# Third and last attention of an eight-stage block: weights and two contexts loaded in the stage in front, first K and V as plain fp32 products, output bias added at another place

### Which function is being tuned?

```python
q = n(x) @ wq + wq_b;  k = ctx @ wk + wk_b;  v = ctx @ wv + wv_b      # ctx: 8 x 375 x 256, 16 heads of 16
attn = softmax(q @ k.T / 4 + neg)                                     # neg: the mask, third attention only
attn = attn * group_prob                                              # third attention only
x = x + tanh(g) * ((attn @ v) @ wo + wo_b)
```

### What was edited?

A class `Early` holds one tile with the four weights, two contexts, the biases and, for the third attention, the first group probabilities and mask. It is allocated ahead of the stage in front and loaded there: in the shift feed-forward behind its own loads, in the sparse feed-forward in two of its three down-weight buffers when these are free. In `narrow_attention` batch 0's K and V become plain fp32 products of the raw tiles; TensorE makes both K pieces ahead of the transposes of the normalized rows; ScalarE, no longer VectorE, evacuates these transposes; it rounds context 1 early, and scales the output bias.

```diff
+class Early:                       # places(): w[k,q,v,o], raw[2] padded to 378, qb, kb, vb, ob, group, mask
+    def load_weights(self, sp):
+        for n, z in self.weights:
+            sp.dma_start(w[n], z.rearrange("(c p) n -> p c n", p=P)).then_inc(self.loaded, 16)
+    def load_rest(self, sp):       # two contexts, four biases, group[0], mask[0]
...
 narrow_attention
-    first = [("K", 0, 0), ("Q", 0, 0), ("K", 1, 0), ("Q", 1, 0), ("V", 0, 0), ("V", 1, 0)]
+    first = [("K", 0, 0), ("K", 1, 0), ("Q", 0, 0), ("Q", 1, 0), ("V", 0, 0), ("V", 1, 0)]
 sync
-                if b > 1:
-                    sp.wait_ge(ctx_low, b - 1)
+                if b == 2:
+                    sp.wait_ge(piece_ready, place["V", 1, 0] + 1)
+                else:
+                    sp.wait_ge(ctx_low, b - 2)
-            load_context(0)
...
-            load_context(1)
-            sp.dma_start(wos, wo.rearrange("(c p) n -> p c n", p=P)).then_inc(w_loaded["o"], 16)
 gpsimd
             pool.wait_ge(norm.xn_done, B)
-            low_context(0)
...
+            pool.wait_ge(early.loaded, early.all_loaded)
             if grouped:
                 negate_mask(0)
             low_context(1)
-            pool.wait_ge(small_loaded, 64)
-            pool.tensor_scalar(obs, obs, tg[0:T, gate:gate + 1], None, ALU.mult).then_inc(biased, 1)
-            pool.wait_ge(biased, 1)
+            pool.wait_ge(bias_scaled, 1)
             pool.tensor_tensor(x[:], x[:], obs.unsqueeze(1).to_broadcast([T, B, D]), ALU.add).then_inc(biased, 1)
 tensor
+                        if b == 0:
+                            mm = pe.matmul(ps[:, 0:EVEN], w_raw["k"][:, c, P * arg:P * arg + P],
+                                           raw_padded[0][:, c, 0:EVEN], start=(c == 0), stop=(c == DC - 1))
+                            continue
... (V of batch 0 alike)
-            pe.wait_ge(evened, 4)
-            norm.tensor(pe)
+            pe.wait_ge(early.loaded, early.all_loaded)
+            pe.wait_ge(padded, 1)
             for j, p in enumerate(first):
-                if p == ("K", 0, 0):
-                    pe.wait_ge(w_low["k"], 1)
                 if p == ("Q", 0, 0):
+                    norm.tensor(pe)
                     pe.wait_ge(wq_scaled, 1)
                     pe.wait_ge(norm.evacuated, DC)
                 if p == ("V", 0, 0):
-                    pe.wait_ge(w_low["v"], 1)
 vector (evacuate K, K; low_weights("k") between, or ahead of the rows where all rows wait for rstd; then Q, Q)
-            low_weights("k")
-            low_weights("v")
-            norm.vector_turned(dve)
+                if n == 1:
+                    low_weights("v")
 scalar
-            high_context(0)
             high_weights("k")
+            act.mul(w_raw["q"], w_raw["q"], SCALE).then_inc(wq_scaled, 1)
...
+            high_context(1)
             high_weights("v")
+            act.mul(obs, obs, tg[0:T, gate:gate + 1]).then_inc(bias_scaled, 1)
             act.activation(warm, zero, ACT.Exp)
+            for n in range(2 * DC):
+                k, c = n // 2, n % 2
+                act.wait_ge(norm.turned, n + 1)
+                act.copy(xs[:, c, 4 * k * T:4 * (k + 1) * T].rearrange("p (b t) -> p b t", b=4), norm.banks[n]
+                         ).then_inc(norm.evacuated, 1)
...
             high_queries(0)
-            high_context(1)
 shift_ffn, behind its own loads
+            early.load_weights(sp)
+            early.load_rest(sp)
 sparse_ffn
-        down_w = [m.sb(f"down{u}", [P, IC, D]) for u in range(DOWN)]
+        down_w = [early.shared[:, u * IC * D:(u + 1) * IC * D].rearrange("p (c d) -> p c d", c=IC) for u in range(2)]
+        down_w.append(m.sb("down2", [P, IC, D]))
... (behind its last store)
+            sp.wait_ge(y_ready, BLOCKS - 2)
+            early.load_weights(sp)
+            sp.wait_ge(y_ready, BLOCKS - 1)
+            early.load_rest(sp)
```

More of the change, by code:

```diff
@@ L229, in tensor, with __init__, places, take @@
             mm.then_inc(self.turned, 1)
-def narrow_attention(nc, st, phase, io, wq, wk, wv, wo, qb, kb, vb, ob, group=None, mask=None, gate=0, next_twice=False, spare=None):
+class Early:
+    PAD = 378
+    WORDS = 4096
+    GROUPED = 4096 + 736
+    def __init__(self, nc, ctx, name, io, wq, wk, wv, wo, qb, kb, vb, ob, group=None, mask=None):
+        self.words = self.WORDS if group is None else self.GROUPED
+        self.shared = ctx.enter_context(nc.sbuf_tensor(f"{name}_early", [P, self.words], F32))
+        self.io, self.weights, self.biases = io, (("k", wk), ("q", wq), ("v", wv), ("o", wo)), (qb, kb, vb, ob)
+        self.group, self.mask = group, mask
+        self.loaded = nc.alloc_semaphore(name=f"{name}_early_loaded")
+        self.all_loaded = 16 * (10 if group is None else 12)
+    def places(self):
+        arena, at = self.shared, 0
+        def take(rows, words, dt=F32):
+            nonlocal at
+            view = arena[0:rows, at:at + words]
+            at += words
+            return view if dt == F32 else view.bitcast(dt)
+        w = {n: take(P, DC * D).rearrange("p (c n) -> p c n", c=DC) for n, z in self.weights}
+        raw = [take(P, DC * self.PAD).rearrange("p (c s) -> p c s", c=DC) for u in range(2)]
+        qbs, kbs, vbs, obs = take(P, DC), take(P, DC), take(P, D), take(T, D)
+        gp = mk = None
+        if self.group is not None:
+            gp, mk = take(T, S2), take(T, S2, I32)
+            at += at % 2
+        assert at <= self.words
+        return w, raw, qbs, kbs, vbs, obs, gp, mk
+    def load_weights(self, sp):
+        w = self.places()[0]
+        for n, z in self.weights:
+            sp.dma_start(w[n], z.rearrange("(c p) n -> p c n", p=P)).then_inc(self.loaded, 16)
+    def load_rest(self, sp):
+        w, raw, qbs, kbs, vbs, obs, gp, mk = self.places()
+        qb, kb, vb, ob = self.biases
+        for b in range(2):
+            sp.dma_start(raw[b][:, :, 0:S2], self.io["ctxT"][:, b].rearrange("(c p) s -> p c s", p=P)
+                         ).then_inc(self.loaded, 16)
+        for z, t in ((kb, kbs), (qb, qbs)):
+            sp.dma_start(t, z.rearrange("(c p) -> p c", p=P), allow_slow_non_contiguous=True).then_inc(self.loaded, 16)
+        sp.dma_start(vbs, broadcast_rows(vb, P)).then_inc(self.loaded, 16)
+        sp.dma_start(obs, broadcast_rows(ob, T)).then_inc(self.loaded, 16)
+        if self.group is not None:
+            sp.dma_start(gp, self.group[0]).then_inc(self.loaded, 16)
+            sp.dma_start(mk, self.mask[0]).then_inc(self.loaded, 16)
@@ L235, in narrow_attention @@
+def narrow_attention(nc, st, phase, early, gate=0, next_twice=False, spare=None):
     x, ident, tg, banks = st["x"], st["ident"], st["tanh_g"], st["banks"]
@@ L241, in narrow_attention @@
     SCALE = 0.25
-    ctxT = io["ctxT"]
+    ctxT, group, mask = early.io["ctxT"], early.group, early.mask
     grouped = group is not None
@@ L248, in heads_of @@
         return [(8 * (i // 2) + 2 * j + i % 2, j) for j in (2 * (n % 2), 2 * (n % 2) + 1)]
-    first = [("K", 0, 0), ("Q", 0, 0), ("K", 1, 0), ("Q", 1, 0), ("V", 0, 0), ("V", 1, 0)]
-    first_bank = [7, 6, 5, 4, 7, 6]
+    first = [("K", 0, 0), ("K", 1, 0), ("Q", 0, 0), ("Q", 1, 0), ("V", 0, 0), ("V", 1, 0)]
+    first_bank = [7, 5, 6, 4, 7, 6]
     later = {8: ("Q", 0, 1), 16: ("Q", 1, 1)}
@@ L272, in narrow_attention @@
         rounded_words = 4 * DC * D + 4 * DC * PAD + 4 * DC * EVEN + 4 * DC * 2 * T
-        m = Memory(nc, ctx, st, phase, words=(ARENA if spare is None else 38400) - rounded_words)
-        w_raw = {n: m.sb(f"w_raw_{n}", [P, DC, D]) for n in "kvq"}
+        m = Memory(nc, ctx, st, phase, words=(ARENA if spare is None else 38400) - rounded_words - early.words)
+        w_raw, raw_padded, qbs, kbs, vbs, obs, gp0, mk0 = early.places()
+        raw = [z[:, :, 0:S2] for z in raw_padded]
+        wos = w_raw["o"]
         w_parts = {n: [m.rounded(f"w{n}_{k}", [P, DC, D]) for k in ("high", "low")] for n in "kv"}
-        wos = m.sb("wo", [P, DC, D])
-        raw = [m.sb(f"raw{u}", [P, DC, S2]) for u in range(2)]
         kvT = [[m.rounded(f"kvT{u}_{k}", [P, DC, PAD]) for k in ("high", "low")] for u in range(2)]
@@ L289, in narrow_attention @@
         total, inv = m.sb("total", [T, 2, H]), m.sb("inv", [T, 2, H])
-        qbs, kbs, qmask = m.sb("qb", [P, DC]), m.sb("kb", [P, DC]), m.sb("qmask", [P, 2])
+        qmask = m.sb("qmask", [P, 2])
         qbm = m.sb("qbm", [P, DC])
-        vbs, obs = m.sb("vb", [P, D]), m.sb("ob", [T, D])
         zero, warm = m.sb("zero", [P, 1]), m.sb("warm", [P, 1])
         if grouped:
-            gp = [m.sb(f"gp{u}", [T, KEYS]) for u in range(2)]
-            mk = [m.sb(f"mk{u}", [T, KEYS], I32) for u in range(2)]
+            gp = [gp0, m.sb("gp1", [T, KEYS])]
+            mk = [mk0, m.sb("mk1", [T, KEYS], I32)]
             neg = [m.sb(f"neg{u}", [T, KEYS]) for u in range(2)]
@@ L303, in narrow_attention @@
         group_loaded = [m.sem(f"group_loaded{u}") for u in range(2)]
```

(100 more changed lines are left out.)

### What did one profiled run look like?

The page is one execution under the profiler, slowest core; times in us unless marked ns, Lnnn a source line. Parts: engine busy times, 40 slices in busy tenths (PEclk is TensorE's granted clock), DMA queues, the critical chain, the costliest instruction groups (busy, mean ns, idle before and its releaser), DMA issues. The chain is left out here.

```text
span 1295.9 us, 23722 instructions
## 1 busy us (share of the span) xinstructions
PE 1161.5 (90%) x8549; PEld 882.3 (68%) x8549; DVE 816.3 (63%) x1970; ACT 664.2 (51%) x1543; POOL 513.2 (40%) x527
## 2 busy tenths in 40 slices
PE   3999999999999779777999974999999589999877
PEld 2777777777777527555677763888888467777545
DVE  6655555645644344676787755766666567777686
ACT  3344544455554332225667641666666157766575
POOL 1355654556555300028788863010000541461132
PEclk9999999999999879787999975999999879999997
DMA  7000000000000115130011024999995360000000
GB/s 194 1 14 12 3 11 13 1 13 1 1 1 1 36 42 159 39 97 23 24 33 38 12 93 142 374 379 378 366 333 181 101 174 14 16 12 2 2 8 22
DMA packets 81459, 109.03 MB, mean 84 GB/s; under 512 B 9664, under 2 KB 57168, under 8 KB 81344
## 3 DMA queue, kind: packets, MB, share of 16 engines
q1 hardware_dynamic: 79568, 102.93, 24.5%
q0 software_dynamic: 1776, 4.59, 1.2%
HBM read 102.91 MB, written 4.59 MB: 83 GB/s over the span
## 5 line engine op out<-in xcount | busy, mean ns | idle before, releaser
L907 POOL TENSOR_SCALAR a_arena<-a_arena 112x487 f32<-112x487 f32 x128 | 192.7, 1517 | 175.4 <-DVE a_arena L1124 175.4
L1213 ACT ACTIVATE a_arena<-banks,a_arena 112x487 f32<-112x487 f32 x128 | 84.3, 663 | 192.0 <-DVE a_arena L1118 192.0
L1118 DVE TENSOR_REDUCE a_arena<-banks 112x2 f32<-112x974 f32 x64 | 75.0, 1172 | 100.0 <-PE banks L995 100.0
L397 POOL TENSOR_TENSOR a_arena<-a_arena 112x375 f32<-112x375 f32 x128 | 114.5, 920 | 24.2 <-ACT a_arena L704 24.0
L513 PE MATMUL banks<-ident,a_arena 112*126 112x112 f32 x768 | 106.2, 275 | 12.8 <-POOL a_arena L397 10.3
L513 PEld LDWEIGHTS banks<-ident,a_arena 112*126 112x126 f32 x768 | 77.6, 144 | 47.3 <-issue 27.3
L2094 DVE TENSOR_TENSOR f_up_low<-f_arena,f_up_high 128x1024 fp32r<-128x1024 f32 x80 | 95.8, 1219 | 9.6 <-ACT f_up_high L2266 9.6
L712 ACT COPY a_arena<-banks 126x336 f32<-126x336 f32 x128 | 56.1, 438 | 72.8 <-PE banks L513 72.8
L2266 ACT CAST f_up_high<-f_arena 128x1024 fp32r<-128x1024 f32 x84 | 84.2, 1056 | 8.4 <-DMA f_arena<-in_L_ffn_w1T 7.8
L2150 POOL DMA_INDIRECT f_arena<-f_rows,f_arena x21 | 20.2, 961 | 171.1 <-PE banks L2188 156.8
L93 PE MATMUL banks<-a_wv_high,a_kvT_high 128*122 128x512 f32 (+1 forms) x224 | 85.6, 382 | 1.9 <-DVE a_kT_low L1070 1.9
(11 more groups left out here) (345 smaller groups left out, 2914.9 us busy)
## 6 DMA issues: line engine op xcount, KB each, us to landing
f_arena<-in_L_ffn_w1T SPq DMA_DIRECT2D x42, 512.0 KB, 7.8
f_arena<-in_L_ffn_w3T SPq DMA_DIRECT2D x42, 512.0 KB, 8.9
f_arena<-in_L_ffn_w2T SPq DMA_DIRECT2D x21, 1024.0 KB, 9.7
a_arena<-in_ctxT SPq DMA_DIRECT2D x24, 375.0 KB, 5.5
a_arena<-in_ctx SPq DMA_DIRECT2D x16, 375.0 KB
f_y<-f_arena SPq DMA_DIRECT2D x19, 128.0 KB, 7.6
a_arena<-in_L_xattn_Wkv SPq DMA_DIRECT2D x2, 1024.0 KB, 10.0
a_arena<-in_fside_BxSxS SPq DMA_DIRECT2D x8, 164.1 KB, 2.3
```

The costliest lines, as they stand in the source:

```text
L397: op = pool.tensor_tensor(z, z, gp[u], ALU.mult)
L907: pool.tensor_scalar(z, z, inv[:, n % 4, s:s + 1], None, ALU.mult).then_inc(p_ready, 1)
L1118: dve.tensor_reduce(negmax[:, n % 4, :], banks[0:T, 0:2, 0:KEYS], AX, ALU.max, negate=True).then_inc(max_ready, 1)
L1213: act.activation(prob[n % PR][s][:, 0:KEYS], banks[0:T, s, 0:KEYS], ACT.Exp, bias=negmax[:, n % 4, s:s + 1], accum_out=total[:, n % 4, s:s ...
```

### How long did it take before?

| what | before |
| --- | --- |
| time, median of 3 runs | 1297.35 us (1296.9 to 1300.2) |
| profiled execution, its time / its span | 1297.6 us / 1295.9 us |
| busy share of the span: PE, DVE, ACT, POOL | 90%, 63%, 51%, 40% |
| third attention's opening, 566 to 580 us: PE busy, granted PE clock | 8.51 of 14.00 us, 0.64 |
| the stretch behind it, 580 to 600 us: PE busy, granted PE clock | 11.82 of 20.00 us, 0.66 |
| third attention at its pace, 630 to 780 us: PE busy, POOL busy | 140.28 and 119.03 of 150.00 us |
| last attention's opening, 1030 to 1045 us: PE busy, granted PE clock | 9.94 of 15.00 us, 0.66 |
| last attention at its pace, 1080 to 1222 us: PE busy | 138.74 of 142.00 us |

### What happened to the run time?

Run time stayed within half a per cent, down by 0.46%.

The changed kernel takes 1291.82 us (median of 10 runs, 1285.35 to 1297.28), the kernel before 1297.15 us beside it (10 runs): ratio 0.9954, 95% interval 0.9937 to 0.9971. That is 5.3 us of the 13 predicted, and outside the range. The profiled execution of the changed kernel, 1296.91 us, lies near the top of its runs; its span is 0.8 us under that of before, so what follows compares the two traces stage by stage and not by their ends.

What follows compares the result with a forecast made beforehand. Both attentions, once running, were taken as bound by TensorE, so opening losses count in full. Third attention 9 us plus last attention 4 us gave 13 us: 1297.35 - 13 = 1284.3 us, range 1279 to 1291.

Steps and rivals of the forecast that it cites:

- The last attention gains the same 4 us: Last attention's opening: with loads moved into the stage in front, first scores come 4 us earlier, as in the third attention.
- a clock that stays up: TensorE's clock staying at full rate: the prediction added nothing to the gain for it.
- 9 us predicted: Third attention: 4 us from earlier first scores plus another 5 us from the earlier output-bias addition.
- the opening's term: Third attention, start to first scores: loads in front let TensorE begin at about 566.6, scores at about 579.6, 4 us earlier.
- The bias term: Third attention: GpSimd's bias addition ends near 579, so transposes follow scores by about 4 us, not 8.8: another 5 us.
- way to slower: TensorE at half clock through transposes, Q and V; 2 MB loads delay sparse stage's gathers 6 us: 1303 us; slower 0.03.

### Why was the prediction right in direction and wrong in size?

The main cause: the change gains in the third attention and, within the spread of the runs, nothing in the last, where GpSimd's moved work holds up the VectorE operations that the first scores wait for. With the last attention and the sparse stage put back to their old form and the third attention left changed, the kernel took 1290.76 us, against 1291.82 us of the whole change and 1297 to 1298.5 us of before. With the whole change, but the held VectorE operations placed ahead of GpSimd's in the last attention, it took 1287.51 us, 3.3 us under the kernel with the old last attention.

**The step that failed: "The last attention gains the same 4 us".** It measured 1.7 us at the first scores (15.8 us behind the stage's start instead of 17.5) and 0.0 at the last output row (191.2 us in both traces). The sum gave Q's evacuation and the splitting of the queries some 2.7 us, as if VectorE worked alone; from TensorE's last Q product to the first scores it was 6.0 us (3.1 before). In the changed order GpSimd's fills and its bias addition fall on just these operations: a 128x2 operation took 2.83 us beside the fills, the low parts of the queries 2.27 us beside the bias addition. With the query bias masked ahead of the fills and the addition put behind the low parts they took 0.23 and 0.63 us, the first scores came at 12.9 us, the last output row 3.5 us sooner, and the kernel took 1287.51 us, 4.3 us less than with the change as it was made.

The low parts of the queries are VectorE's last step ahead of the first scores. They read two tensors in SBUF, as the bias addition does. In all six openings in which the addition was already running when they came they took 1.24 to 3.02 us and ended 0.5 us behind it; without it beside them they took 0.62 to 0.63. This is what the Trainium skill's page "SBUF — State Buffer", section "Who interferes with whom", states: "A DVE instruction with two SBUF inputs contends with a GpSimd instruction that reads SBUF".

The 128x2 operation is a tensor-with-scalar operation, and was held by fills, which only write. The same section of the Trainium skill counts this form among those that can take both port pairs, and says that then whoever issues first keeps the shared pair for its whole instruction and the other waits. The traces agree in part. In the last attention the operation was held over two fills one behind the other, in the third it ended with the first of two (1.31 us), and moved ahead of the fills it took its 0.23 us though a GpSimd operation of 2.05 us on 112x8 elements was already running. So not every GpSimd operation holds it, and which do was not tested. K's evacuation, which reads PSUM, was not held by the fills themselves: it took its 0.60 us beside them once the 128x2 operation no longer stood in front of it.

**What was left of the 1.7 us went to half clock, as far as the traces tell.** The changed trace shows a granted clock of 0.51, the 1.2 GHz level, from 1041 to 1058 us, behind a TensorE idle for 2.5 us ahead of the first scores and 2.3 us behind them; before, it was idle for 0.9 and 2.4 us there, and the low stretch was 10 us long. The first transposes of probabilities were 1.8 us ahead, the first output row 0.3 us behind. The prediction added nothing for "a clock that stays up"; that stretches of half clock lie elsewhere and can take a gain back was not priced. No run here changes the clock by itself, but the third attention's own traces give a price: the same code, 18.5 and 18.6 us to the first transposes, came to its first output row after 55.3 us with 10 us at half clock and after 57.7 us with 16.5.

**Third attention: 9 us predicted; 7.5 us at the first transposes, 4.9 to 6.8 us at the last output row.** The changed kernel, the one with the old last attention and the one with the hold removed give 192.7, 194.5 and 194.6 us to the last output row against 199.5. The order of events was as forecast up to the low parts of the queries, which the addition held; the opening's term was too big. It was put at 4 us with the first scores near 579.6, but its own pieces come to more: both K's until 572.2, transposes 1.7, two Q pieces 3.3, Q's evacuation and splitting 2.7 end at 579.9, and the evacuation named between them, some 0.5 us in the traces, has no price. That makes 580.4, a gain of 3.2 us. Measured were 2.8: TensorE began after 0.3 us as predicted, both K's took 5.35 us (5.6 predicted), but the bias addition, forecast to end near 579, 12.6 us behind the start, ended 13.8 us behind it and held the low parts of the queries. With context 1 rounded late again they were not held, and the scores came 3.4 us sooner than before. The bias term, put at 5 us, came where it was forecast: the transposes followed the scores by 4.0 us, before by 8.8. It was worth less further on: with context 1 rounded late again the stage took 196.2 us, 1.6 to 3.5 us more than with it early, and the kernel took 1297.35 us. Neither part alone moved the time much: that kernel, with the new opening, and the old kernel with context 1 rounded early, at 1297.38 us, were both 1.2 us under the kernel before. In the latter the transposes came at 23.7 us instead of 26.0, the scores 2.3 us later.

**The prediction's way to slower did not come.** It was half clock through transposes, Q and V and new loads that delay the sparse stage by 6 us. The loads put behind the sparse stage's work left it at 264.4 us (264.0 before), and TensorE reached full clock before Q.

**Open.** In the profiled execution of the change the last stage, untouched, took 79.4 us instead of 74.8, with more of it at half clock (mean 0.80 instead of 0.84). Six traces of six kernels show 74.7 to 79.4 us for it; both traces above 79 belong to kernels with the last attention as changed, but a kernel whose last attention is as before has 76.5. Whether the change brings this about, or where the low stretches fall is chance, was not tested. The changed kernel's runs spread over 12 us, and the traced one is among the slowest: its mean granted clock is 0.935, that of the two fastest, 1285.35 and 1286.70 us, 0.940 and 0.941. No trace shows whether the last attention gained in those two; all six runs with the old last attention are slower than they are, 1290.33 us and more.

### What carries over to other kernels?

When work is moved into a wait, look at which engine shares something with the engine that ends the wait: GpSimd's additions and fills, moved up to run "while scores are awaited", became the thing that the scores awaited. Order VectorE's small SBUF-only operations ahead of GpSimd's long ones, or make GpSimd wait for them; here that was worth 3.5 us in the last attention's traces and 4.3 us in the kernel's median, nearly as much as the whole change. Where loads move into the stage in front, price the chain of small operations left behind them with the operations that will now run beside them, not with their durations alone.

### What did the runs show that was not expected?

A VectorE operation on two elements per partition took 2.83 us, twelve times its 0.23 us, because GpSimd had begun a row of fills, the last two of them together 2.69 us; the operation in the queue behind it, K's evacuation, showed 2.70 us for the same reason and 0.60 us without. The hold showed as the long duration of these operations, not as idle time. The unchanged last stage varied by 4.7 us between traces (74.7 to 79.4 us) at a mean granted clock of 0.84 and 0.80.

The trace of before already showed such a hold, on the operation that makes the low part of K's weights from two tensors in SBUF: 1.92 us in the third attention, begun behind a GpSimd subtraction of two such tensors that took 1.77 us, and 0.68 us in the last, where it began first.

```profile
570.68 1.77 POOL L371 TENSOR_TENSOR a_kvT_low<-a_arena,a_kvT_high 128x750 fp32r<-128x750 f32 x1 [2.72 <-ACT a_kvT_high L688]
571.08 1.92 DVE L605 TENSOR_TENSOR a_wk_low<-a_arena,a_wk_high 128x512 fp32r<-128x512 f32 x1 [1.27 <-ACT a_wk_high L692]
...
1035.12 0.68 DVE L605 TENSOR_TENSOR a_wk_low<-a_arena,a_wk_high 128x512 fp32r<-128x512 f32 x1
1035.29 2.15 POOL L371 TENSOR_TENSOR a_kvT_low<-a_arena,a_kvT_high 128x750 fp32r<-128x750 f32 x1 [2.79 <-DVE a_arena L198]
```

From these rows the price of a hold could have been put into the sum ahead of the change.
